# Another order of the work inside a routing step

**Profile.** How to read it: one execution, slowest core, us unless ns; L and a number is a source line. 1 busy time by engine, 2 the same in 40 slices (tenths; PEclk the granted TensorE clock), 3 DMA queues, 4 the chain that set the end, 5 groups by cost and what they waited for, 6 DMA issues and landing times.

```text
span 1287.3 us, 19319 instructions
## 1 busy us (share of the span) xinstructions
PE 1188.6 (92%) x5225; PEld 720.9 (56%) x5225; DVE 993.9 (77%) x3345; ACT 830.6 (65%) x1342; POOL 693.6 (54%) x848
## 2 busy tenths in 40 slices
PE   6999979859999999999999999999999997669867
PEld 5888854424445555455545555455555554548867
DVE  7999945656888888888888888888888877856436
ACT  2444432257878788788887887877878875535335
POOL 5878731224454545545545455455454566647775
PEclk9999989969999999999999999999999999669669
DMA  2000000040000100200200200200200020336553
GB/s 92 2 1 2 2 25 1 0 156 0 1 1 27 64 1 11 80 1 2 89 1 1 91 1 1 91 1 1 96 1 1 1 82 1 59 81 200 155 179 93
DMA packets 41881, 54.52 MB, mean 42 GB/s; under 512 B 13573, under 2 KB 31463, under 8 KB 41776
## 3 DMA queue, kind: packets, MB, share of 16 engines
q1 hardware_dynamic: 34608, 41.49, 10.0%
q0 software_dynamic: 7168, 11.81, 3.2%
HBM read 39.37 MB, written 24.66 MB: 50 GB/s over the span
## 4 chain that ended last, share of the span: by engine, by line
PE 67%; POOL 4%; issue 3%; DMA 2%; DVE 2%; ACT 2%; POOLq 0%; ACTq 0%; DVEq 0%
PE bank L838 17%; PE bank L754 16%; PE bank L426 5%; PE bank L784 4%; PE bank L868 4%; PE bank L786 4%; PE bank L462 4%; PE bank L788 4%; PE bank L926 2%; PE bank L946 2%; PE bank L934 1%; DMA xt<-contrib,sum_row 1%; POOL c_pay L1385 1%; PE bank L883 1%; PE bank L887 1%
## 5 line engine op out<-in xcount | busy, mean ns | idle before, releaser
L754 PE MATMUL bank<-xt,wf 128*128 128x512 f32 x512 | 241.1, 594 | 1.5 <-ACT c_second L957 1.5
L957 ACT ACTIVATE c_second<-bank,wf 128x512 f32<-128x512 f32 x256 | 175.5, 688 | 96.1 <-PE bank L754 82.7
L838 PE MATMUL bank<-c_second,wf 128*128 128x512 f32 x512 | 230.3, 593 | 0.0
L453 DVE TENSOR_SCALAR c_third<-bank,c_ln_mv,c_ln_rstd 128x128 f32<-128x128 f32 x512 | 174.5, 403 | 15.4 <-POOL c_ln_rstd L446 13.9
L433 DVE BATCH_NORM_STATS2 c_ln_st<-bank 128x6 f32<-128x128 f32 x512 | 113.9, 285 | 74.9 <-PE bank L426 74.9
L838 PEld LDWEIGHTS bank<-c_second,wf 128*128 128x128 f32 x512 | 97.2, 190 | 120.3 <-issue 120.3
L754 PEld LDWEIGHTS bank<-xt,wf 128*128 128x128 f32 x512 | 92.4, 191 | 93.8 <-issue 93.0
L446 POOL TENSOR_TENSOR c_ln_rstd<-c_ln_var,mhalf 128x4 f32<-128x4 f32 x128 | 132.2, 1032 | 10.0
L1378 POOL TENSOR_TENSOR c_first<-c_first 128x512 f32<-128x512 f32 x64 | 81.0, 1266 | 101.9 <-ACT c_first L989 101.9
L1391 POOL TENSOR_TENSOR c_third<-c_third,xt 128x512 f32<-128x512 f32 x64 | 81.0, 1266 | 77.3 <-ACT c_third L1011 77.3
L1399 POOL TENSOR_TENSOR c_third<-c_third,xt 128x512 f32<-128x512 f32 x64 | 81.5, 1273 | 64.7 <-ACT c_third L1032 64.7
(11 more groups left out here) (223 smaller groups left out, 2541.2 us busy)
## 6 DMA issues: line engine op xcount, KB each, us to landing
contrib<-zeros SPq DMA_DIRECT2D x32, 512.0 KB, 4.9
c_first<-in_wgu SPq DMA_DIRECT2D x32, 192.0 KB
c_first<-in_wd SPq DMA_DIRECT2D x32, 96.0 KB
wf<-in_w SPq DMA_DIRECT2D x8, 258.0 KB, 2.9
wf<-in_w SPq DMA_DIRECT2D x8, 256.5 KB, 2.9
xt<-in_xt SPq DMA_DIRECT2D x8, 256.0 KB, 5.0
rows<-base SPq DMA_DIRECT2D x8, 256.0 KB, 4.3
out<-c_third SPq DMA_DIRECT2D x32, 64.0 KB, 1.8
```

Of the source, the lines that this page charges most:

```text
L453: ts = dve.tensor_scalar(L.xn[:, c % L.ring, j, :], L.fwd[:, j * D:(j + 1) * D], L.mv[:, j, 0:1], L.rstd[:, c % 2, j:j + 1], ALU.subtract, ...
L754: pe.matmul(b_h[j % 2][:], k.wf1[:, g % 2, j * P:(j + 1) * P], k.xt[:, at(c)], start=True, stop=True).then_inc(hp_done, 1)
L838: mm = pe.matmul(b_g[:], k.wf2[:, g % 2, j * D:(j + 1) * D], h[:, c % 2, j, :], start=j == 0, stop=j == NF - 1)
L957: act.activation(h[:, c % 2, j, :], b_h[j % 2][:], ACT.Gelu_apprx_tanh, bias=k.wf1[:, g % 2, FF + j:FF + j + 1]).then_inc(hg_done, 1)
```

**Starting point.**

| what | value |
|---|---|
| median of 3 runs | 1292.39 us (1291.12 to 1295.15) |
| the profiled execution | 1289.25 us, its span 1287.3 us |
| TensorE matmul busy | 1188.6 us (92%) |
| VectorE busy | 993.9 us (77%) |
| ScalarE busy | 830.6 us (65%) |
| GpSimd busy | 693.6 us (54%) |

**Reference program.**

```python
x = _layernorm(x + _L1_attn_ref(x, ...))            # eight blocks, then this norm
logits = x @ router_w.T                             # 64 experts
probs = softmax(logits)
topk_w, topk_ids = top_k(probs, 8)
topk_w = topk_w / topk_w.sum(-1, keepdims=True)
onehot = flat_e[:, None] == arange(64)[None, :]
pos = cumsum(onehot, axis=0)[arange(N), flat_e] - 1 # place of a token in its expert's queue
valid = pos < 64                                    # capacity of an expert
```

**Patch.** No operation is added or left out; operations are put elsewhere in the order of their engines.

- TensorE: the forward transposes of chunk c move from the start of step c to the end of step c - 1. The matmuls for the places come first in a step, then the transposes back, then the second half of the table.
- ScalarE: the copy of the transposes back moves behind the copies of the places and the counts.
- VectorE: the reduction to the lowest place moves behind the mask.
- GpSimd: the subtraction of the maximum moves from the end of step c + 1 to step c + 2, behind the inverse roots and ahead of the payload. The sum y of chunk c moves from the end of step c - 1 to the end of step c - 2.

```diff
--- before.py
+++ after.py
@@ -786,26 +786,6 @@
                     pe.matmul(b_k[:], w[:, D:2 * D], k.xt[:, at(c)], start=True, stop=True).then_inc(k_done, 1)
                     done(pe, kv_done, s, 1)
                     pe.matmul(b_v[:], w[:, 2 * D:3 * D], k.xt[:, at(c)], start=True, stop=True).then_inc(v_done, 1)
-                if (c := of(r, 3, NC + 1)) is not None and c >= 1:
-                    tab_half(c - 1, 2)
-                if (c := of(r, 0, NC)) is not None:
-                    pe.wait_ge(y_done, c + 1)
-                    if c >= 1:
-                        pe.wait_ge(xn_done, c)
-                    else:
-                        pe.wait_ge(qf_done, N)
-                    for j in range(TPC):
-                        mm = pe.transpose(d_fwd[:, j * D:(j + 1) * D], y[:, c % 2, j * D:(j + 1) * D], k.ident[:])
-                    mm.then_inc(fwd_done, 1)
-                if (c := of(r, 1, NC)) is not None:
-                    pe.wait_ge(xn_done, c + 1)
-                    if c >= 1:
-                        pe.wait_ge(zt_done, c)
-                    else:
-                        pe.wait_ge(kf_done, N)
-                    for j in range(TPC):
-                        mm = pe.transpose(d_back[:, j * D:(j + 1) * D], k.base[:, c * TPC + j, :], k.ident[:])
-                    mm.then_inc(back_done, 1)
                 if (c := of(r, 2, NC)) is not None:
                     m = mask[:, c, :, :]
                     pe.wait_ge(const_done, 8)
@@ -828,6 +808,17 @@
                         for i in range(TPC):
                             mm = pe.matmul(d_cnt, k.ones[:], m[:, i, :], start=(c == 0 and i == 0), stop=i == TPC - 1, skip_group_check=True)
                         mm.then_inc(cnt_done, 1)
+                if (c := of(r, 1, NC)) is not None:
+                    pe.wait_ge(xn_done, c + 1)
+                    if c >= 1:
+                        pe.wait_ge(zt_done, c)
+                    else:
+                        pe.wait_ge(kf_done, N)
+                    for j in range(TPC):
+                        mm = pe.transpose(d_back[:, j * D:(j + 1) * D], k.base[:, c * TPC + j, :], k.ident[:])
+                    mm.then_inc(back_done, 1)
+                if (c := of(r, 3, NC + 1)) is not None and c >= 1:
+                    tab_half(c - 1, 2)
                 if i := item(s, A_W2):
                     n, g, c = i
                     if c == 0:
@@ -867,6 +858,15 @@
                     done(pe, g2_done, s, A_W2)
                     pe.matmul(b_g[:], wo_kv[:, c % 2, :], qz[:, c % 2, :], start=True, stop=True).then_inc(wo_done, 1)
                 w1_half(s, 2)
+                if (c := of(r + 1, 0, NC)) is not None:
+                    pe.wait_ge(y_done, c + 1)
+                    if c >= 1:
+                        pe.wait_ge(xn_done, c)
+                    else:
+                        pe.wait_ge(qf_done, N)
+                    for j in range(TPC):
+                        mm = pe.transpose(d_fwd[:, j * D:(j + 1) * D], y[:, c % 2, j * D:(j + 1) * D], k.ident[:])
+                    mm.then_inc(fwd_done, 1)
                 if i := item(s, A_N2):
                     n, g, c = i
                     done(pe, x1_done, s, A_N1)
@@ -989,9 +989,6 @@
                     act.activation(z[:], lz[:], ACT.Exp, scale=-1.0).then_inc(z_done, 1)
                 if s <= N:
                     act.preload_act_table_set(GELU_SET)
-                if (c := of(r, 1, NC)) is not None:
-                    act.wait_ge(back_done, c + 1)
-                    act.activation(k.xt[:, at(c)], d_back[:], ACT.Copy).then_inc(zt_done, 1)
                 if (c := of(r, 2, NC)) is not None:
                     act.wait_ge(pos_done, c + 1)
                     if c < NC - 1:
@@ -1002,6 +999,9 @@
                                    bias=vbias[:], scale=0.125).then_inc(pos8_done, 1)
                     if c < NC - 1:
                         act.activation(cnt[:], d_cnt, ACT.Copy).then_inc(cntb_done, 1)
+                if (c := of(r, 1, NC)) is not None:
+                    act.wait_ge(back_done, c + 1)
+                    act.activation(k.xt[:, at(c)], d_back[:], ACT.Copy).then_inc(zt_done, 1)
                 if (c := of(r, 3, NC)) is not None:
                     pay_half(c, 0)
                 if i := item(s, A_W2):
@@ -1210,7 +1210,6 @@
                                       hi_of[:].rearrange("p (b e) -> p b e", e=HALF).unsqueeze(1).to_broadcast(shape),
                                       fl[:, c % 2, :, :].rearrange("p j (g e) -> p (j g) e", e=HALF).unsqueeze(2).to_broadcast(shape),
                                       ALU.is_equal).then_inc(hi_hot, 1)
-                    dve.tensor_reduce(low[:, tiles(c)], fl[:, c % 2, :, :], AX.X, ALU.min).then_inc(low_done, 1)
                 if i := item(s, A_N2):
                     n, g, c = i
                     norm_apply(dve, k, L2, n, c)
@@ -1236,6 +1235,8 @@
                     dve.wait_ge(rep_done, c + 1)
                     dve.tensor_tensor(mask[:, c, :, :], rest_[:], lg[:, c % 4, :, :], ALU.not_equal).then_inc(mask_done, 1)
                     dve.tensor_tensor(d8[:, c, :, :], m8[:, c % 4, :, :], m8[:, c % 4, :, 0:1].to_broadcast([P, TPC, 8]), ALU.subtract).then_inc(d8_done, 1)
+                if (c := of(r, 2, NC)) is not None:
+                    dve.tensor_reduce(low[:, tiles(c)], fl[:, c % 2, :, :], AX.X, ALU.min).then_inc(low_done, 1)
                 for c in (range(QUIET - 1) if r == QUIET + 1 else (r - 3,) if QUIET + 1 < r < NC + 3 else ()):
                     dve.wait_ge(e8_done, c + 1)
                     if c >= 1:
@@ -1376,6 +1377,10 @@
                     pool.wait_ge(z_done, n + 1)
                     done(pool, wo_done, s, A_WO + 2)
                     pool.tensor_tensor(qz[:, c % 2, :], qf[:, c % 2, :], z[:], ALU.mult).then_inc(qz_done, 1)
+                if (c := of(r, 2, NC)) is not None:
+                    pool.wait_ge(top_done, c + 1)
+                    pool.tensor_tensor(side[:, c, :, 0:E], lg[:, c % 4, :, :], m8[:, c % 4, :, 0:1].to_broadcast([P, TPC, E]), ALU.subtract)\
+                        .then_inc(sub_done, 1)
                 if (c := of(r, 3, NC)) is not None:
                     pool.wait_ge(const_done, 8)
                     pool.wait_ge(lo_hot, c + 1)
@@ -1397,15 +1402,11 @@
                     pool.wait_ge(g1_done, n + 1)
                     done(pool, L1.fwd_done, s, A_WO + 2)
                     pool.tensor_tensor(L1.y[:, c % 2, :], g1[:], k.xt[:, at(c)], ALU.add).then_inc(L1.y_ready, 1)
-                if (c := of(r + 1, 0, NC)) is not None:
+                if (c := of(r + 2, 0, NC)) is not None:
                     pool.wait_ge(x_ready, N + c + 1)
                     if c >= 2:
                         pool.wait_ge(fwd_done, c - 1)
                     pool.tensor_tensor(y[:, c % 2, :], k.xt0[:, at(c)], k.xt[:, at(c)], ALU.add).then_inc(y_done, 1)
-                if (c := of(r, 1, NC)) is not None:
-                    pool.wait_ge(top_done, c + 1)
-                    pool.tensor_tensor(side[:, c, :, 0:E], lg[:, c % 4, :, :], m8[:, c % 4, :, 0:1].to_broadcast([P, TPC, E]), ALU.subtract)\
-                        .then_inc(sub_done, 1)
 
             pool.wait_ge(side_out, 16 * NC)
             pool.wait_ge(x_out, 16 * NC)
```

**Outcome.** The kernel needs nearly the same time, 0.27% less.

The changed kernel takes 1290.43 us (median of 7 runs, 1288.86 to 1292.36), the kernel before 1293.97 us in the same comparison (7 runs, 1291.12 to 1296.48). The ratio is 0.9973, with a 95% interval of 0.996 to 0.9985: faster by about 3.5 us, or 0.27%. The forecast was 1283.5 us, between 1279.5 and 1288.0.

What follows compares the result with a forecast made beforehand. No engine is full in the routing, some 100 of 1,292 us; rings of dependent engine work set its steps. Gains of 5, 2.3 and 2.5 us sum to 9.8, less 1 us for interference: 1,283.5 us, between 1,279.5 and 1,288.0.

Steps and rivals of the forecast that it cites:

- gains of 9.8 us: Routing steps: 5 us in three steps, 2.3 us in two drain steps and 2.5 us in the first two.
- 1 us off for VectorE and GpSimd meeting: Whole routing: 1 us taken off the gains because the two engines slow each other where they now meet.
- 5 us for the three routing steps behind the drain: Steps with statistics after the last block: transposes already done, about 7.7 us each, 1.7 us less in each of three.
- 2.3 us for the two last steps of the drain: Where the last block drains: 3.5 us of VectorE's transpose wait goes, the 0.62 us subtraction costs twice.
- 2.5 us for the first two steps: First two steps: TensorE's 1.26 us wait behind y goes in each, since y now runs a step early.
- the step without statistics: Step without forward transposes or statistics, 7.50 us mask to mask; steps with statistics were expected to approach it, about 7.7 us.
- the ring that the forecast named as its rival: Transposes waiting for ScalarE's normalization, plus 5.0 us of subtraction, eat the gain: about 1,293 us; within 0.3% 0.10, slower 0.03.
- 4.0 us that VectorE waits for the transposes before: Two drain steps: VectorE's transpose waits, 4.0 us in all and at most 1.9 at once; 3.5 us of it goes.
- 1.26 us of y in the chain that ended last: First two steps: TensorE said to wait 1.26 us behind GpSimd's sum y, counted twice as 2.5 us.

**Why the prediction was wrong.**

The forecast added up gains of 9.8 us and took 1 us off for VectorE and GpSimd meeting; measured are 3.5 us. The direction was right and the size was not: the range ended at 1288.0 us, and the median is 1290.43. In the profiles its 5 us for the three routing steps behind the drain (the steps in which the last block still runs) came to 2.93 us, its 2.3 us for the two last steps of the drain to a loss of 0.30 us, and its 2.5 us for the first two steps to 0.13 us; 0.88 us came in a step that it gave nothing.

**The main cause of the outcome.** The gain of 3.5 us is made by two parts of the change together. The forward transposes are ready before VectorE needs them, and the places' matmuls are first in TensorE's step. With the sum and the transposes put back the kernel was at 0.9996 of the time before (interval 0.9983 to 1.001), with the order of the places put back, on TensorE, ScalarE and VectorE, at 1.000 (0.998 to 1.002); with both it is at 0.9973 (0.996 to 0.9985). In both of these runs the subtraction stayed in its new place; neither part was run without it. In the profiles the two parts do not weigh alike: with the sum and the transposes put back the three routing steps still kept 1.87 of their 2.93 us, but the drain lost 1.44 us in one step and the other kept 0.10 us; with the order of the places put back the three steps together were 0.73 us longer than before. The rest of the forecast gain was not there to be had, because other work and other waits hold the steps once the transposes do not: ScalarE's queue, VectorE's own work, TensorE's wait for ScalarE's normalization, and GpSimd's wait for VectorE's comparisons.

**The routing steps behind the drain: the wait was seen, the length of a step was mis-sized.** The forecast took the step without statistics, 7.50 us, as the model and expected 7.7 us three times, 5 us less. This is the term that was most off. The three steps came out at 9.01, 8.00 and 8.71 us, against 9.40, 9.55 and 9.70 before, and each is held by something else once the transposes no longer hold it.
- In the first, the copy of the places waits on ScalarE behind a table load of 1.28 us and three pairs of exponentials, and starts 2.79 us after the mask ends at 1100.90; VectorE stands 1.63 us for it. The changed kernel's rows:

```profile
1100.48 0.42 DVE L1236 TENSOR_TENSOR c_side<-c_rest,c_lg 128x256 bf16<-128x256 f32 x1
...
1101.09 1.28 ACT L1042 ACT_TABLE_LOAD   x1
...
1103.69 0.45 ACT L998 ACTIVATE c_v<-bank,c_vbias 128x256 f32<-128x256 f32 x1
...
1104.18 0.34 DVE L1177 TENSOR_SCALAR c_fl<-c_v 128x256 bf16<-128x256 f32 x1 [1.63 <-ACT c_v L998]
```

- In the second, VectorE is never idle between the mask and the rounding of the places. It needs 2.85 us for differences, lowest places, three sums with their reciprocals and the statistics. TensorE's clock does not set this step: it took 8.00 us at a granted clock of 0.90, and 7.99 us at 0.50 in the kernel with a second bank for the transposes. The step is 1.55 us shorter than before, and 0.97 us of that is busy time of VectorE (8.48 to 7.51 us), a gain that the forecast did not count. Before, the mask and the differences behind it ran beside GpSimd's sum (from 1107.05 to 1108.34) and subtraction:

```profile
1107.63 0.99 DVE L1237 TENSOR_TENSOR c_side<-c_rest,c_lg 128x256 bf16<-128x256 f32 x1
...
1108.55 0.61 DVE L1238 TENSOR_TENSOR c_d<-c_m 128x32 f32<-128x32 f32 x1
```

After, only the mask still meets the end of a sum, and the two take 0.85 us less:

```profile
1109.49 0.57 DVE L1236 TENSOR_TENSOR c_side<-c_rest,c_lg 128x256 bf16<-128x256 f32 x1
...
1109.98 0.18 DVE L1237 TENSOR_TENSOR c_d<-c_m 128x32 f32<-128x32 f32 x1
```

- In the third, TensorE stands 4.16 us for ScalarE to normalize the chunk before, and the places behind that wait start 1.09 us after their mask. This is the ring that the forecast named as its rival. It was given the power, with the subtraction, to take the whole gain; with the wait taken away by a second bank this step fell from 8.71 to 7.27 us, and the last mask came 0.95 us earlier. It is real and takes about 1 us. The step's own gain over the kernel before, 0.99 us, is not free of the clock: TensorE's granted clock in it was 0.50 before and 0.80 after. The places' first matmul took 0.42 us in both, so their own speed is not the difference; the share of the clock in the rest was not separated.

**The two drain steps: one wait counted in the wrong step, one cost not seen.** The forecast gave the two last steps of the drain 3.5 of the 4.0 us that VectorE waits for the transposes before, less 0.62 us for the subtraction in each, 2.3 us in all. Of that wait, 1.76 us lie in the last drain step and 1.85 us in the step behind the drain, which had been counted already; the third, 0.41 us, lies earlier. The two rows of the kernel before:

```profile
1088.22 0.89 DVE L1152 BATCH_NORM_STATS2 c_st<-bank 128x6 f32<-128x128 f32 x4 [1.76 <-PE bank L798]
...
1100.61 0.89 DVE L1152 BATCH_NORM_STATS2 c_st<-bank 128x6 f32<-128x128 f32 x4 [1.85 <-PE bank L798]
```

The last drain step gained 0.98 us, close to 1.76 - 0.62 = 1.14. The one before it had no such wait to lose and grew from 12.37 to 13.65 us. There GpSimd's inverse root now starts 0.10 us after a comparison of VectorE and takes 2.00 us instead of 1.21, and the subtraction stands in front of the block's second norm. With the subtraction alone put back the step took 13.09 us; with the inverse root 0.3 us earlier it took 12.86 us. The forecast took off 1 us for meetings of the two engines over the whole routing; the inverse root alone lost 0.79 us of that in this one step, and for the subtraction the step had no gain to pay from.

**The first two steps: a chain read as a wait.** The forecast took the 1.26 us of y in the chain that ended last as TensorE's wait, twice. The timeline before shows the transposes waiting 0.58 us each; the rest of y ran behind TensorE's own matmuls.

```profile
1039.98 0.66 PE L798 MATMUL bank<-ident,c_y 128*128 128x128 f32 x4 [0.58 <-POOL c_y L1404]
...
1050.91 0.66 PE L798 MATMUL bank<-ident,c_y 128*128 128x128 f32 x4 [0.58 <-POOL c_y L1404]
```

And the transposes only moved into the step ahead, which grew from 12.26 to 12.55 us. This step and the first two of the routing together gained 0.13 us, not 2.5.

**What was not in the forecast.** The step without statistics also fell, from 7.51 to 6.63 us. The lowest places, no longer between the comparisons and the next mask, make 0.33 us of it. Another 0.48 us lies between the start of the places' matmuls and their copy on ScalarE, 1.26 us before and 0.78 us after; the first of these matmuls took 0.37 us before and 0.27 us after. TensorE's granted clock in this step was 0.50 before and 0.65 after, so this part goes with the clock, and it was luck. In the three variants that had 0.50 here (the subtraction put back, the sum and transposes put back, the inverse root earlier) the places took 0.37 us again, and VectorE then waited 0.27 us for the logits, so little of the 0.33 us was left either: the step took 7.40 to 7.54 us. In the variant with the second bank, at 0.76, the places also took 0.37 us, but there was no such wait, and the step took 7.11 us. The clock was not varied by itself.

VectorE's comparisons are `tensor_tensor` with both inputs in SBUF. The Trainium skill says of such operations (SBUF — State Buffer, section "Who interferes with whom") that they contend with GpSimd instructions that read SBUF, and that the order of issue decides which of the two blocks. The traces agree where GpSimd's operation came second: 2.00 us behind the start of the comparison and 1.16 us ahead of it, for the same inverse root. They do not show a block the other way for this operation: the comparison that started 0.31 us behind that root took 1.23 us, no longer than elsewhere.

**What to carry to other kernels.**

When work is moved off a wait, write down for each step what would hold it next, on every engine, and give each step its own bound; one step that looks free is no model for the others. A new order changes which operations of two engines meet: list the meetings that go as well as those that come. An early operation on an in-order engine must not wait for something late, since all behind it waits too: give it its own buffer, and put what the next engine needs ahead of it. A releaser in the chain that ended last is not a wait of its length; the idle time in the timeline's row is.

**What the runs showed of the hardware.**

The price of a small GpSimd operation hangs on the moment of its start: the inverse root on four columns takes 1.01 to 1.21 us ahead of a comparison of 1.22 us, and 1.99 to 2.01 us when it starts 0.10 or 0.11 us behind its start, ten times in the seven traces. A long GpSimd operation also holds VectorE: with GpSimd's sum of 2.23 us under way (in the kernel with the subtraction put back), VectorE's comparison took 2.29 us.

The granted clock of TensorE in the same step of the same work differed between kernels. The step without statistics in the kernel before and in the changed one (start and end; length; busy us and instructions of PE, PEld, DVE, ACT, POOL; granted clock; DMA share; GB/s):

```profile
1126.88:1134.39 7.51, 5.12 (x36) 4.32 (x34) 5.88 (x22) 3.21 (x8) 2.15 (x4) 0.50 0.23 64
```

```profile
1126.20:1132.83 6.63, 4.66 (x38) 4.12 (x38) 5.81 (x21) 3.10 (x8) 2.74 (x5) 0.65 0.25 70
```

0.50 is the level of 1.2 GHz throughout; 0.65 is a stretch that holds both levels. At the lower one the logits' matmuls took 1.94 us in this step of the kernel before, at the higher one 1.00 us in the drain. In the changed kernel's step the first matmul of the places still took 0.27 us and the logits behind them 1.97 us. Before this step TensorE had been at 0.50 in the kernel before and at 0.80 in the changed one. What raised it there was not tried.
